# Two-layer cross-attention: layer-0 queries as split products of high and low parts, with new orders, banks and engines of copies

**Trace summary.** How to read it: one execution, slowest core, us unless ns; L and a number is a source line. 1 busy time by engine, 2 the same in 40 slices (tenths; PEclk the granted TensorE clock), 3 DMA queues, 4 the chain that set the end, 5 groups by cost and what they waited for, 6 DMA issues and landing times.

```text
span 68.3 us, 1402 instructions; the slowest of 8 cores (67.6 to 68.3 us)
## 1 busy us (share of the span) xinstructions
PE 62.3 (91%) x434; PEld 58.1 (85%) x434; DVE 53.5 (78%) x191; ACT 38.5 (56%) x124; POOL 26.4 (39%) x44
## 2 busy tenths in 40 slices
PE   4999397999999999999999999999999999999900
PEld 4999295899899998989999999999999899999700
DVE  0084269999859999999999796999999985688830
ACT  0713029597999799989793186006032596892200
POOL 5204040564474599992269596105540000000000
PEclk9999999999999999999999999999999999999998
DMA  0968999999999850000000000000000000000763
GB/s 1 260 104 183 304 303 290 342 294 284 294 302 305 266 230 29 0 0 0 10 0 0 0 0 0 0 0 0 0 0 0 14 0 0 0 0 0 270 233 111
DMA packets 3990, 7.56 MB, mean 111 GB/s; under 512 B 400, under 2 KB 1680, under 8 KB 3984
## 3 DMA queue, kind: packets, MB, share of 16 engines
q1 hardware_dynamic: 3552, 6.70, 31.9%
q10 hardware_dynamic: 432, 0.79, 4.8%
HBM read 6.44 MB, written 1.05 MB: 110 GB/s over the span
## 4 chain that ended last, share of the span: by engine, by line
PE 70%; DVE 12%; DMA 10%; issue 1%; POOL 1%; SPq 1%; DVEq 0%
PE bank L622 22%; DMA X<-in_all 10%; PE bank L615 6%; PE bank L617 6%; PE bank L616 6%; PE bank L721 4%; PE bank L752 4%; PE bank L765 4%; PE bank L822 3%; PE bank L793 3%; PE bank L805 3%; PE bank L816 3%; DVE X L1198 2%; PE bank L758 2%; DVE prob L1110 2%; DVE nmax L1128 2%
## 5 line engine op out<-in xcount | busy, mean ns | idle before, releaser
L622 PE MATMUL bank<-xT,A 128*128 128x256 f32 x32 | 7.8, 382 | 0.0
L393 ACT ACTIVATE xT<-bank 128x512 f32<-128x512 f32 x7 | 4.2, 604 | 6.2 <-PE bank L793 6.2
L622 PEld LDWEIGHTS bank<-xT,A 128*128 128x128 f32 x32 | 5.8, 190 | 0.8
L303 POOL TENSOR_TENSOR rstd<-wide_var,nhalf 128x4 f32<-128x4 f32 x4 | 4.1, 1031 | 5.5 <-DVE wide_var L1033 5.5
L299 POOL TENSOR_TENSOR rstd<-wide_var,nhalf 128x2 f32<-128x2 f32 x4 | 2.9, 719 | 7.9 <-DVE wide_var L1017 7.9
L503 ACT ACTIVATE prob<-bank,nmax 128x128 f32<-128x128 f32 x16 | 5.6, 367 | 0.5 <-DVE nmax L1128 0.4
L629 PE MATMUL bank<-zeros 128*128 128x128 f32 x22 | 4.7, 395 | 1.0 <-POOL zeros L279 1.0
L615 PE MATMUL bank<-Fhi,hi 128*128 128x258 f32 x16 | 5.3, 333 | 0.0
L629 PEld LDWEIGHTS bank<-zeros 128*128 128x128 f32 x22 | 4.5, 305 | 1.0 <-POOL zeros L279 1.0
L393 ACT ACTIVATE probT<-bank 128x256 f32<-128x256 f32 (+1 forms) x7 | 3.2, 479 | 3.6 <-PE bank L758 2.9
L307 POOL TENSOR_TENSOR orstd<-out_var,nhalf 128x2 f32<-128x2 f32 x4 | 2.8, 705 | 5.9 <-DVE out_var L1157 5.9
(11 more groups left out here) (149 smaller groups left out, 194.0 us busy)
## 6 DMA issues: line engine op xcount, KB each, us to landing
YV<-in_all SPq DMA_DIRECT2D x4, 256.0 KB, 9.8
X<-in_all SPq DMA_DIRECT2D x3, 256.0 KB, 9.6
value_w<-in_all SPq DMA_DIRECT2D x2, 384.0 KB, 10.8
out<-X SPq DMA_DIRECT2D x3, 256.0 KB, 2.5
row<-in_all SPq DMA_DIRECT2D x1, 640.0 KB, 14.0
WqT<-in_all ACTq DMA_DIRECT2D x2, 257.0 KB, 7.7
turned<-in_all SPq DMA_DIRECT2D x1, 512.0 KB, 14.6
Y1T<-in_all SPq DMA_DIRECT2D x1, 512.0 KB, 15.2
```

The lines of the kernel that those rows point to most:

```text
L303: pool.tensor_tensor(rstd[g][:, PER:STATS], wide_var[g][:, PER:STATS], nhalf[:], ALU.pow).then_inc(yv_rooted, 1)
L393: act.activation(dst, src, ACT.Copy, scale=scale).then_inc(s, 1)
L622: last = pe.matmul(dst, lhsT, rhs, start=(k == 0), stop=(k == len(terms) - 1))
```

**Timings so far.**

- median of 3 runs: 70.42 us (70.24 to 70.58)
- the profiled execution: 70.43 us, span of its slowest core 68.3 us
- TensorE matmul busy: 62.3 us (91%)
- TensorE weight load busy: 58.1 us (85%)
- VectorE busy: 53.5 us (78%)
- ScalarE busy: 38.5 us (56%)
- GpSimd busy: 26.4 us (39%)
- chain of waits, shares of the span: PE 70%, DVE 12%, DMA 10%

**Computes.**

```python
def _cma(x1, x2, ...):                       # layer 0, once with ctx_512, once with fside
    q = _ln(x1) @ Wq + bq                    # x1 = x: 128 x 256 a sequence
    k = _ln(x2) @ Wk + bk                    # x2: 128 x 128 a sequence
    v = _ln(x2) @ Wv + bv
    attn = softmax(q @ k.T * scale)          # scale = 256 ** -0.5
    return (attn @ v) @ Wo + bo
out = cma(x, ctx_512) + cma(x, fside) + x
out = _ln(out) @ fc_W + fc_b + out
# layer 1: the queries are out, keys and values ctx_512, no layer norm
Q, K, V = out @ Wq1 + bq1, ctx_512 @ Wk1 + bk1, ctx_512 @ Wv1 + bv1
return out + (softmax(Q @ K.T * scale) @ V) @ Wo1 + bo1
```

**Patch.** The layer-0 queries of all groups become split products. ScalarE's copy of x transposed writes a high part into `hi`, VectorE subtracts it from PSUM to give `lo` (`low_x`); in the same way A becomes `Ahi` and `Alo` (`low_A`). `x1T` gets a buffer of its own. All lists of steps and all tables of banks are new, with some copies on another engine: one C, the copy of M and all layer-0 copies of x and context transposed on ScalarE, some layer-1 copies on VectorE, two of the layer-1 key offsets on ScalarE, and the normalising of group 1's probabilities on GpSimd. A few waits stand alone in TensorE's list. Lists are cut here.

```diff
-XT_BANK = (3, 6, 6, 2)
-YVT_BANK = (7, 0, 7, 7)
-T_BANK = (0, 5, 1, 1)
+XT_BANK = (1, 7, 7, 2)
+YVT_BANK = (2, 2, 4, 5)
+T_BANK = (1, 5, 1, 2)
...
+R1_SCALAR = ((1, 1), (3, 0))
+R1_VECTOR = ((0, 0), (0, 1), (1, 0), (2, 0), (2, 1), (3, 1))
...
-        A = [sb(f"A{a}", [128, CQ, DK]) for a in range(2)]
+        Ahi = [sb(f"Ahi{a}", [128, CQ, DK], F32R) for a in range(2)]
+        Alo = [sb(f"Alo{a}", [128, CQ, DK], F32R) for a in range(2)]
...
-        xT = each("xT", [128, 512])
-        x1T = xT
+        x1T = each("x1T", [128, 512])
...
             mul_mean()
+            norm_probs(1)
+            mul_b0()
+            norm_probs(2)
+            low_W(0)
             mul_bf()
-            mul_b0()
-            low_W(0)
-            norm_probs(2)
             norm_probs(3)
             low_F()
             root_out(0)
-            bias_o(0)
             bias_o(1)
             root_out(1)
+            bias_o(2)
+            bias_o(3)
             root_out(2)
-            bias_o(2)
             root_out(3)
...
+            def make_C(a):
+                act.wait_ge(Wk_loaded[0], 16)
+                act.wait_ge(idents_made, 1)
+                act.activation(C[a][:], center[:], ACT.Identity, bias=col[:, B2 + a:B2 + a + 1],
+                               scale=col[:, G2 + a:G2 + a + 1]).then_inc(C_made[a], 1)
...
-                    last = act.activation(A[a][:, d, :], bank[AT_BANK[a]][:, 128 * d:128 * d + 128], ACT.Copy,
+                    last = act.activation(Ahi[a][:, d, :], bank[AT_BANK[a]][:, 128 * d:128 * d + 128], ACT.Copy,
...
+            def copy_M():
+                act.wait_ge(M_multiplied, 1)
+                copy(Mf[:], product_M(), M_copied, SCALE)
...
-                copy(xT[g][:], bank[XT_BANK[g]][:], xT_copied[g])
+                copy(hi[g][:], bank[XT_BANK[g]][:], xT_copied)
...
+            def key_bias(g, b):
+
+                act.wait_ge(c1_ready, 1)
+                act.wait_ge(o_biased[g], 1)
+                act.wait_ge(fc_ready, PER * g + b + 1)
+                act.activation(X1[g][:, b, DQ:DQ + 1], bank[FC_BANK[g][b]][:, DQ + 1:DQ + 2], ACT.Identity, bias=cc[:, 3:4],
+                               scale=1.0).then_inc(r1_scaled, 1)
...
             warm_exp()
+            make_C(0)
             copy_keys(0)
+            copy_xT(0)
             copy_A(0)
             copy_keys(1)
             scale_A(0)
-            copy_xT(0)
             copy_A(1)
             copy_xT(1)
             scale_A(1)
+            copy_M()
             norm_fside(0)
...
             def queries(g, a):
-                pe.wait_ge(A_ready[a], 1)
-                pe.wait_ge(xT_copied[g], 1)
-                last = product(bank[T_BANK[g]][:, 256 * a:256 * a + 256],
-                               *((A[a][:, d, :], xT[g][:, 256 * d:256 * d + 256]) for d in range(CQ)))
+                pe.wait_ge(A_split, a + 1)
+                pe.wait_ge(x_split, g + 1)
+                for d in range(CQ):
+                    at = slice(256 * d, 256 * d + 256)
+                    last = split(bank[T_BANK[g]][:, 256 * a:256 * a + 256], Ahi[a][:, d, :], Alo[a][:, d, :],
+                                 hi[g][:, at], lo[g][:, at], d == 0, d == CQ - 1)
                 if a == 1:
                     last.then_inc(t_ready, 1)
 
...
             keys(0)
+            turn_x(0)
+            multiply_A(0)
+            keys(1)
             turn_b1()
             warm_clock(3, bank[7][:, 0:128])
-            multiply_A(0)
-            turn_x(0)
-            keys(1)
             turn_A(0)
+            multiply_A(1)
             turn_x(1)
-            multiply_A(1)
-            queries(0, 0)
             turn_A(1)
             multiply_M()
-            queries(1, 0)
+            queries(0, 0)
+            turn_key_bias()
             queries(0, 1)
             values(0)
+            queries(1, 0)
             turn_yv(0)
...
+            pe.wait_ge(tT_copied[2], 1)
+            multiply_W1()
+            scores(2)
             turn_probs(0)
-            scores(2)
-            turn_yv(3)
             queries(3, 0)
             queries(3, 1)
+            pe.wait_ge(exp_done, 2)
+            turn_yv(3)
             context(0)
+            pe.wait_ge(exp_done, 3)
             turn_probs(1)
-            turn_key_bias()
+            scores(3)
             turn_mean()
-            multiply_W(1)
-            scores(3)
+            pe.wait_ge(W_ready, 2)
             context(1)
-            multiply_W1()
+            pe.wait_ge(W_biased, 1)
+            turn_probs(2)
+            project(0)
+            project(1)
+            context(2)
...
+            pe.wait_ge(final_added, 1)
             project1(2, 1)
             project1(3, 0)
+            pe.wait_ge(final_added, 2)
...
+            def low_A(a):
+                dve.wait_ge(A_ready, a + 1)
+                for d in range(CQ):
+                    last = dve.scalar_tensor_tensor(out=Alo[a][:, d, :], in0=bank[AT_BANK[a]][:, 128 * d:128 * d + 128],
+                                                    scalar=col[:, G1 + 2 * a + d:G1 + 2 * a + d + 1],
+                                                    in1=Ahi[a][:, d, :].bitcast(F32), op0=ALU.mult, op1=ALU.subtract)
+                last.then_inc(A_split, 1)
+
+            def low_x(g):
+                dve.wait_ge(xT_copied, g + 1)
+                low(lo[g][:], bank[XT_BANK[g]][:], hi[g][:], x_split)
...
-            make_C(0)
+            make_C(1)
             measure_x(0)
             scale_x(0)
             norm_x(0)
             measure_x(1)
             scale_x(1)
-            make_C(1)
+            low_x(0)
             norm_x(1)
             measure_yv(0)
             query_offset(0)
             scale_yv(0)
+            low_A(0)
             measure_x(2)
+            low_A(1)
+            low_x(1)
+            measure_yv(1)
+            scale_x(2)
+            scale_yv(1)
             query_offset(1)
-            scale_x(2)
-            measure_yv(1)
             norm_x(2)
-            scale_yv(1)
+            measure_yv(2)
             measure_x(3)
-            copy_M()
-            measure_yv(2)
+            low_x(2)
             scale_yv(2)
-            largest(0)
             measure_yv(3)
             scale_x(3)
-            norm_fside(2)
+            scale_yv(3)
+            largest(0)
             norm_ctx(2)
-            scale_yv(3)
             norm_x(3)
+            copy_t(2)
+            largest(1)
             invert_sums(0)
             norm_probs(0)
-            largest(1)
-            norm_ctx(3)
-            copy_xT(3)
+            low_x(3)
             largest(2)
+            norm_fside(3)
+            invert_sums(1)
...
```

More of the change, by code:

```diff
@@ L42 @@
 BO, LNG_ROW, LNB_ROW, BV1_ROW, NROW = 0, 2, 3, 4, 5
[L45 to L50, removed]
-XT_BANK = (3, 6, 6, 2)
-YVT_BANK = (7, 0, 7, 7)
-T_BANK = (0, 5, 1, 1)
[L54 to L65, removed]
+B1_BANK, M_BANK, W1_BANK, C1_BANK, WR_BANK, MEAN_BANK, BIAS_BANK = 4, 2, 1, 0, 3, 5, 2
+K_BANK = (0, 3)
+A_BANK = (2, 6)
+AT_BANK = (5, 0)
+V_BANK = (6, 4)
+W_BANK = (0, 7)
+XT_BANK = (1, 7, 7, 2)
+YVT_BANK = (2, 2, 4, 5)
+T_BANK = (1, 5, 1, 2)
+S_BANK = (6, 5, 6, 2)
+PT_BANK = (4, 6, 0, 7)
+CT_BANK = (4, 7, 4, 6)
+PROJ_BANK = (6, 1, 1, 7)
+OT_BANK = (5, 3, 5, 3)
+X1T_BANK = (0, 7, 6, 6)
+T1_BANK = (2, 3, 7, 7)
+P1T_BANK = (0, 0, 5, 0)
+C1T_BANK = (4, 2, 7, 4)
+FC_BANK = ((2, 4), (6, 1), (4, 0), (1, 4))
+S1_BANK = ((5, 2), (5, 3), (2, 1), (3, 4))
+PROJ1_BANK = ((6, 1), (5, 3), (2, 6), (7, 1))
+R1_SCALAR = ((1, 1), (3, 0))
+R1_VECTOR = ((0, 0), (0, 1), (1, 0), (2, 0), (2, 1), (3, 1))
 def build(nc, x, yv, y1T, rows, wk, wqT, values_w, layer1_keys_w, layer1_values_w, fc_w, turned_w, out):
@@ L167, in build @@
         A_turned = sem("A_turned")
-        A_ready = [sem(f"A_ready{a}") for a in range(2)]
+        A_ready, A_split = sem("A_ready"), sem("A_split")
         c_ready = sem("c_ready")
         V_ready = sem("V_ready")
-        V_copied = [sem(f"V_copied{a}") for a in range(2)]
+        V_copied = sem("V_copied")
         W_multiplied = sem("W_multiplied")
@@ L195, in build @@
         fside_normed = [sem(f"fside_normed{g}") for g in range(NG)]
-        xT_ready, xT_copied = sem("xT_ready"), [sem(f"xT_copied{g}") for g in range(NG)]
-        yvT_ready, yvT_copied = sem("yvT_ready"), [sem(f"yvT_copied{g}") for g in range(NG)]
+        xT_ready, xT_copied = sem("xT_ready"), sem("xT_copied")
+        x_split = sem("x_split")
+        yvT_ready, yvT_copied = sem("yvT_ready"), sem("yvT_copied")
         t_ready, tT_copied = sem("t_ready"), [sem(f"tT_copied{g}") for g in range(NG)]
@@ L209, in build @@
         fc_ready, x1_added = sem("fc_ready"), sem("x1_added")
-        r1_parted = sem("r1_parted")
-        x1T_ready, x1T_copied = sem("x1T_ready"), sem("x1T_copied")
+        r1_parted, r1_scaled = sem("r1_parted"), sem("r1_scaled")
+        x1T_ready, x1T_copied = sem("x1T_ready"), [sem(f"x1T_copied{g}") for g in range(NG)]
```

(214 more changed lines are left out.)

27 lines of the change are left out of this document (9 added, 18 removed).

**Outcome.** The edit cost 3.6% of the run time.

The changed kernel takes 73.07 us (72.54 to 73.56) against 70.50 us of the kernel before in the same runs: 1.036 times as long, 95% interval 1.032 to 1.041. In a second set of executions, on one chip throughout, it took 72.06 us against 70.12 us, ratio 1.026 (1.019 to 1.032). The forecast was 70.0 us. Some executions are slow (the cores of one die longer at a lower granted clock, or a time over 1.5% above the fastest of the same kernel); the ratios leave them out, the medians keep them.

The account below looks back on a forecast made before the run. The prediction took TensorE to set the pace from 11 to 63.7 us, except about five microseconds through VectorE. From 70.4 us it took 1.2 us of products and added 0.8 us of waits: 70.0 us, 8 times in 10 between 68.7 and 71.4.

Parts of the forecast that it names:

- TensorE's arithmetic: Layer-0 queries: sixteen products fall from 0.43 to 0.36 us each, 6.9 to 5.7 us together, 1.2 us off the path.
- the sum: Whole kernel: 70.4 us less 1.2 us of TensorE's work plus 0.8 us of new waits gives 70.0 us.
- VectorE as the one that can't keep up: Ahead of 25 us: some 1.3 us of VectorE's added work doesn't fit, partly becoming TensorE waits for low parts or normalised x.
- the bound: VectorE's four 128x128 subtractions for A: each at most 0.48 us, the time of a row twice as wide.
- 0.8 us of new waits: TensorE's net new waits, counted at 0.8 us since values and W products can fill some holes.
- adverse case: Low parts and waits for W's halves ahead of context(1) idle TensorE 2 us between 13 and 34 us: 71.2 us.

**Why the prediction was wrong.**

**The main cause.** The forecast was a small gain, 70.0 us; the kernel became 3.6% slower, 73.07 us. The cause is TensorE's clock in the opening, the work ahead of the first query product, and the split products have no part in the loss. Before, the transposes for the bias and three warming products stood right behind the first keys product and kept TensorE at work until 6.3 to 7.6 us, by core. The change put them behind the first transpose of x and the first product for A. TensorE then stood idle for 1.3 to 1.9 us, waiting for the first normalised x, with little work done before. On four of eight cores in one profile and five in another it then ran at 1.2 GHz instead of 2.4 GHz for all or part of the stretch from about 8 to 12 us. On some of these cores the clock hadn't risen ahead of the wait, on others it had and fell behind it; the first product of A took up to 2.08 us instead of 1.03 us. The slowest core got to its first query product at 16.4 us, the best at 13.5 us, and the time is that of the slowest. With these steps alone put back the changed kernel took 70.35 us on a chip where the unedited one took 72.06 us and the kernel before 70.12 us. In another set of executions, four products on zeros in the idle time, with the order left as it was, gave 70.06 us, and the steps put back gave 69.97 us. The kernel before, given the changed opening, showed the same half speed on five of eight cores, with the first product of A at 1.49 to 1.92 us; its time rose from 72.79 to 74.34 us, but a lowered clock behind 20 us is mixed into that.

A wait alone isn't enough: core 5 of the kernel before waited 1.84 us behind the transposes and warming products and kept the full clock, and four cores of the changed kernel kept it behind 1.3 to 1.9 us. Which cores fall, and how much work ahead is enough, stays open.

The Trainium skill, page "TensorE: Matmul & The Clock Gate", Part 1, says that the throttled clock is TensorE's default state and that activity releases it. These traces agree: on core 2 of the changed kernel the product for A takes 1.92 us right behind the wait, and the second one 1.03 us when TensorE has worked on without a long pause (from 13.71 us).

**TensorE's arithmetic: right.** Sixteen products were to fall from 0.43 to 0.36 us each. The chain of waits shows 0.12 us for each of the three matmuls, and with full-precision queries put back (and the old opening) the two cores with an undisturbed clock needed 0.8 to 1.4 us more, around the 1.2 us of the sum.

**VectorE as the one that can't keep up: wrong mechanism.** The prediction had TensorE wait for the low parts or for x because VectorE had more to do ahead of 25 us than idle time for it. The subtractions took 0.68 and 0.35 us, 0.13 us less each for A than the bound, and between 15 and 25 us TensorE was idle for 0.13 us. The low part of the first x (0.68 us) took the place of making one C (0.35 us) and of part of a wait for GpSimd, 0.59 us before and 0.23 us after on core 5.

**0.8 us of new waits: about the right size, at another place.** TensorE waits 1.0 us for the low part of W, at the end of GpSimd's queue of normalising, weighting and normalising (1.04, 1.25 and 1.00 us, then 0.73 us for the low part itself). The prediction had this wait only in its adverse case. It stands there with full-precision queries too, so the new orders bring it and not the split: the diff puts this subtraction behind the normalising of groups 1 and 2 on GpSimd. With W's parts made earlier the wait fell away and the stretch behind the first query product shrank by 0.9 us. It is where most of the 1.2 us went: from the first query product on, the changed kernel is only about 0.45 us shorter for the same work. With its old opening the whole kernel is level with the kernel before (ratio 1.001, interval 0.9985 to 1.004); where the last 0.45 us went wasn't traced.

**The step that failed.** The loss came from a term that the sum didn't have. It took the opening as unchanged and looked only from 11 us on, at full clock throughout, though the diff shows the warming products moving behind a wait. Its strongest adverse case had 2 us of idle time between 13 and 34 us and reached 71.2 us. The loss was earlier, ahead of the first query product, and came from slow work: 8.32 us on core 2 from the first transpose of x to the first query product, where core 6 needed 5.77 us.

**What to carry to other kernels.**

When a change reorders the first steps of TensorE's list, check what keeps it at work ahead of its first long wait, and read the durations of the first products on every core: the slowest core sets the time, and here the best core alone, at 67.5 us, looked better than any before. Work that only warms the engine belongs ahead of the first long wait, not behind it. When work is cut from a saturated engine, look for the explicit waits in its list and follow each back through the other engines' queues; here one late subtraction of 0.73 us made TensorE wait 1.0 us, against 1.2 us saved.

**What the runs showed of the hardware.**

The granted clock is not always the clock of the work: in the changed kernel core 2 reads 1.00 from 5 to 15 us, while four transposes take 1.06 us (from 11.49 us) and four of the same shape 0.60 us later (from 14.58 us).

There is a third level. On one chip both kernels with full-precision queries that were profiled had cores at a granted clock of 0.81 between about 20 and 37 us, while the two with split queries, on the same chip, had none under 0.99 over the whole span. The kernel before took 72.79 us there and 70.12 to 70.65 us in the other three groups of runs; no trace of it was taken on that chip, so that it met the same limit is likely and not shown. Five of its seven executions had a core at a mean granted clock of 0.96 or less there, and so had four of five of the changed kernel with its old opening and full-precision queries (72.81 us); with split queries none of eight had one under 0.987, and that kernel took 69.97 us. So on that chip the split queries went with a gain of 2.8 us, more than their arithmetic of 1.2 us on TensorE. The Trainium skill, page "TensorE: Matmul & The Clock Gate", Part 1, tells of a peak-current limit of 13/16, 0.81, that takes the whole die. The level agrees with 0.81 here; the reach does not, as cores 6 and 7 were at 0.81 while cores 4 and 5 of the same die were at 1.00, and the measurement decides. Whether split products draw less current, or another trait of these kernels keeps them clear of it, stays open.
